# Cross attentions written out block by block, with the first one's weighting a head later and its context turns moved

## The chip, the cores and the metric

The kernel runs on one core of a Trainium2 chip. The metric is the device time of one execution in microseconds (us); lower is better. Engines: PE (TensorE, matmul and transpose), DVE (VectorE), ACT (ScalarE), POOL (GpSimd) and SP (SyncE, which here only issues DMAs). Each engine runs its own instruction stream in order and waits for the others through semaphores.

## The reference

Two layers over 128 latent rows `x` of width 256. Each layer is a cross attention to a context of 12544 rows, a self attention and a routed feed-forward, each added to `x`. The change touches only the two cross attentions, both with 16 heads:

```python
# layer 0: head dim 16, masked, biases; x normalised first
q = _split_heads(query @ Wq + bq); k = _split_heads(key @ Wk + bk); v = _split_heads(value @ Wv + bv)
scores = jnp.einsum('bhqd,bhkd->bhqk', q, k) / np.sqrt(D_K)
scores = jnp.where(mask == 0, -1e12, scores)
out = jnp.einsum('bhqk,bhkd->bhqd', jax.nn.softmax(scores, axis=-1), v)   # then @ Wo + bo
...
# layer 1: head dim 64, no mask; keys and values from the context, 128 memories of x beside them
dots = jnp.einsum('bhid,bhjd->bhij', q, k) * scale
out = jnp.einsum('bhij,bhjd->bhid', jax.nn.softmax(dots, axis=-1), v)     # then @ Wo + bo
```

## The kernel before

Both cross attentions are one class, `Cross` (`L0` masked, `L1` not), and one schedule. The 12544 keys are cut into 14 blocks of 896 (7 tiles of 128). Within a block the work goes in 16 periods, one for each head `h`; each engine has a `period` function of its own that walks the same list of groups. What happens in a period of L0, in PE's order:

- `scores` (L1386): the scores of head h into PSUM `ps_s`. DVE's `maximum` (L934) adds the mask and takes the running maximum, ACT's `exps` (L783) makes the probabilities of head h in period h+1.
- `keys` (L1361, L1365), in even periods: two heads' keys turned into `kT`; ACT or DVE copies them out.
- `natural` (L1346 and the bias at L1349), in 14 of 16 periods: one tile of keys and values projected from `ctxT`; ACT copies the leading half of the digits (L756), DVE the trailing half (L907).
- `probs` (L1297): the probabilities of head h-2 turned by PE, for the heads that are not "sent"; copied out by ACT (L756) and DVE (L907).
- `factors` (L1476), in periods 3 and 11: the rescaling of the running output.
- `context` (L1334): a quarter of the next block's context turned into `ctxT`. `context_at` puts the quarters (chunk, range) = (0,0), (1,0), (0,1), (1,1) into periods 0, 2, 4 and 6.
- `weighted` (L1423), last in its period: the probabilities of four heads times their values, 56 matmuls. `weighted_at` gives the group of heads 4g to 4g+3 to period 4g+7, so to periods 7, 11, 15 and 3 of the next block. This text calls them W0 to W3.

`keys`, `natural`, `probs`, `factors` and `context` all go through three PSUM banks (`RING`), in the fixed rotation of `banks` over the 40 groups of a block. A group can start only when DVE (or ACT) has copied out the group that had its bank before; DVE and ACT copy in the order of the groups.

Ten of the 16 heads of L0 (`sent0` = 0, 1, 2, 4, 6, 8, 9, 10, 12, 14) are not turned by PE. POOL splits their probabilities into two halves (L691, L693) and SP turns them by a DMA transpose into `probsT` (L511). `weighted` waits for the transposes of its heads: W1 (heads 4 to 7) for those of heads 4 and 6. SP's order in a block (`masked_block`): the mask of the next block, the transposes of heads 0, 1, 2 and 4; then, when the last context group has been turned, the load of the context after next (L474, 896 KB), and, when that group is copied out, the store of the turned context for layer 1 (L481, 896 KB); then the transposes of heads 6, 8, 9, 10, 12 and 14.

In L1 there is no mask, no context turn and no bias, the keys are turned by DMA too, and two heads are weighted at a time.

`all_blocks` runs the 14 blocks on every engine: block 0 is written out, a device loop (`Fori`) runs over 4 passes of three blocks, and block 13 is written out (SP in L0: three passes, and the last four blocks written out). So the loop is turned from block 3 to 4, from 6 to 7 and from 9 to 10; it is entered at block 1 and left at block 13. In the loop the bounds of the waits are computed from the loop's register; in written-out blocks they are constants.

Of the kernel before, what the change touches and what calls it, by code (L numbers as in the profile page):

```python
# [18 lines left out]
NBLK = KEYS // BLK  # L19
# [10 lines left out]
class Cross:  # L30
# [67 lines left out]

    def context_at(self, h):

        r = {0: (0, 0), 2: (1, 0), 4: (0, 1), 6: (1, 1)}.get(h)
        return [] if self.kept or r is None else [("context", *r)]

    def period(self, h, kind):
# [40 lines left out]

    def weighted_at(self, h):

        return (h - 7) // self.together if (h - 7) % self.together == 0 else None

    def slot(self, m, n):  # L150

# [26 lines left out]
def perceiver(nc, a, out):  # L178
    ctx = ExitStack()
    with ctx:  # L180
# [265 lines left out]
            with eng.Fori(0, E // SLOTS - 1) as i:  # L446
                body(i + 1)

        def all_blocks(eng, body, head=1, tail=1):

            for b in range(head):
                body(b, b % 3, "first")
            with eng.Fori(0, (NBLK - head - tail) // 3) as i:
                for u in range(3):
                    body(i * 3 + (head + u), (head + u) % 3, "body")
            for b in range(NBLK - tail, NBLK):
                body(b, b % 3, "final" if b == NBLK - 1 else "body")

        block = ctx.enter_context(nc.Block())

# [2 lines left out]
        def _(sp):  # L463
# [9 lines left out]
            def ctx_load(L, b):  # L473
                sp.dma_start(ctx_nat[:, :, :], ctx_blocks[b]).then_inc(L.ctx_in, 16)  # L474

            def ctxT_store(L, b, place):

                bank, seq = place(L.context_groups()[-1])
                sp.wait_ge(L.ring_free[bank], seq)
                sp.sem_inc(sp_asked, 1)  # L480
                sp.dma_start(kept_ctxT[b], ctxT[:, :, :, :]).then_inc(ctx_stored, 16)  # L481
# [13 lines left out]
            def transpose_keys(L, half, slot, tiles, place):  # L495

                bank, seq = place(("natural", half, tiles[-1]))
                sp.wait_ge(L.ring_free[bank], seq)
                sp.sem_inc(sp_asked, 1)
                sp.dma_start_transpose(  # L500
                    kT_half[half][:, tiles[0]:tiles[-1] + 1, :, :].rearrange("p t h k -> p (t h) k"),
                    half_of_keys(L, slot, tiles)).then_inc(L.keys_in[half], 16)
# [69 lines left out]
            def masked_stream():  # L572

                bank, seq = L0.at_first(L0.context_groups()[-1])
                sp.wait_ge(L0.ring_full[bank], seq)
                ctx_load(L0, 1)
                ctxT_store(L0, 0, L0.at_first)
                all_blocks(sp, masked_block, 1, 4)

            def kept_stream():  # L580

                for tiles in ((0, 1), (2, 3), (4, 5), (6,)):
                    transpose_keys(L1, 0, 0, tiles, L1.at_first)
                all_blocks(sp, kept_block)

            w0 = (a["L0_ffn_W_in"], a["L0_ffn_W_out"])
            w1 = (a["L1_ffn_W1"], a["L1_ffn_W2"])
# [41 lines left out]
        def _(pool):  # L629
# [24 lines left out]
            def mask_convert(b, m):  # L654
                pool.wait_ge(mask_in, (b + 1) * 16)

                pool.tensor_tensor(pad[:, 1:2], headmask[:, 0:1], headmask[:, 1:2], ALU.add)
                pool.tensor_scalar(masks[m].bitcast(FP32), masks[m], 0.0, -MASKED, ALU.is_equal,
                                   ALU.mult).then_inc(mask_ready, 1)
# [22 lines left out]
            def halves(L, b, h, kind):  # L682

                n = L.sent_at(b, h)
                hi, lo = halves_of(L, h)[:, 0:BLK], halves_of(L, h)[:, BLK:2 * BLK]
                if kind != "first" or L.used_at(0, h) > L.uses_before + 1:
                    pool.wait_ge(L.sent_in[L.way_of(h)], (L.used_at(b, h) - 1) * 16)
                    pool.sem_inc(pool_asked, 1)
                pool.wait_ge(L.probs, b * HEADS + (h + 1))
                pool.sem_inc(pool_asked, 1)  # L690
                pool.tensor_copy(hi, whole(L, h)).then_inc(L.lead, 1)  # L691
                pool.wait_ge(L.lead, n)
                pool.tensor_tensor(lo, whole(L, h), hi, ALU.subtract).then_inc(L.split, 1)  # L693

            def shift_half(L, b, m, q):

                heads = slice(8 * q, 8 * q + 8)
                pool.wait_ge(L.negmax, b * HEADS + (8 * q + 8))
                pool.tensor_tensor(shift[:, heads], neg[:, m, heads], neg[:, (m + 2) % 3, heads],
                                   ALU.subtract).then_inc(L.shift, 1)  # L700

            def add_sums(L, b, q):

                heads = slice(8 * q, 8 * q + 8)
                n = b * 2 + (q + 1)
                pool.wait_ge(L.probs, b * HEADS + (8 * q + 8))
                pool.sem_inc(pool_asked, 1)
                pool.wait_ge(L.corr, n)
                pool.tensor_tensor(den[:, heads], den[:, heads], by_row(L)[:, heads, 0], ALU.mult).then_inc(L.scaled, 1)
                pool.wait_ge(L.scaled, n)  # L710
                pool.tensor_tensor(den[:, heads], den[:, heads], rowsum[:, heads], ALU.add).then_inc(L.sums, 1)

            def cross(L):
                half = len(L.sent) // 2

                def block_of_halves(b, m, kind):
                    for i, h in enumerate(L.sent):
                        if i == half and L.masked and kind != "final":
                            mask_convert(b + 1, (m + 1) % 3)
                        halves(L, b, h, kind)  # L720
                        if i == 2 and kind != "first":
                            add_sums(L, b - 1, 1)
                        if i == half + 2:
                            add_sums(L, b, 0)
                        if i % half == half - 1:
                            shift_half(L, b, m, i // half)
                    if kind == "final":
                        add_sums(L, b, 1)

                all_blocks(pool, block_of_halves)  # L730

            cross(L0)
            cross(L1)


        @block.scalar
        def _(act):
# [20 lines left out]
            def context(L, places):  # L758
                for (_, c, r), at in places:
                    leading(L, at, ctxT[:, 0, c, r * 512:(BLK if r else 512)], 384 if r else 512)  # L760
# [50 lines left out]
            def cross(L):  # L811
                context(L, [(g, L.at_first(g)) for g in L.context_groups()])
                for g in L.before:
                    if g[0] == "natural":
                        natural(L, g[1], g[1], g[2], L.at_first(g))
                if not L.crossbar:
                    keys(L, 0, L.at_first(("keys", 0)))

                def block_of_heads(b, m, kind):
                    for h in range(HEADS + (7 if kind == "final" else 0)):  # L820
                        period(L, b, m, h, kind)

                all_blocks(act, block_of_heads)

            def softmax_exps(tag, src):
                after(act, tag + ".shifted")
# [50 lines left out]
        def _(dve):  # L877
# [102 lines left out]
            def cross(L):  # L980
                context(L, [(g, L.at_first(g), i + 1) for i, g in enumerate(L.context_groups())])
                for g in L.before:
                    if g[0] == "natural":
                        natural(L, g[1], g[1], g[2], L.at_first(g), L.before.index(g) + 1)
                if not L.crossbar:
                    keys(L, 1, L.at_first(("keys", 1)))

                def block_of_heads(b, m, kind):
                    for h in range(HEADS + (7 if kind == "final" else 0)):
                        period(L, b, m, h, kind)  # L990

                all_blocks(dve, block_of_heads)

            def split_weights(parts):

# [297 lines left out]
        def _(pe):  # L1293
# [185 lines left out]
            def cross(L):  # L1479
                if L.kept:  # L1480
                    for r in range(2):
                        pe.wait_ge(ctxT_in[r], 16)
                else:
                    pe.wait_ge(L.ctx_in, 16)
                for g in L.context_groups():
                    context(L, g, L.at_first(g))
                out_of_ring(L, [L.at_first(c) for c in L.last_in_banks(L.context_groups())])
                for g in L.before:
                    if g[0] == "natural":
                        project_keys(L, g[1], g[2], L.at_first(g))  # L1490
                for x in ([] if L.crossbar else (0, 1)):
                    turn_keys(L, x, 0, L.at_first(("keys", x)), L.at_first)

                def block_of_heads(b, m, kind):
                    for h in range(HEADS + (7 if kind == "final" else 0)):
                        period(L, b, m, h, kind)

                all_blocks(pe, block_of_heads)

            def experts(tag, E, base):  # L1500
                after(pe, tag + ".comb")
# [222 lines left out]
```

## Time and profile before

| | us |
|---|---|
| median of 3 runs | 1797.57 |
| the runs | 1788.4, 1797.57, 1798.89 |
| the profiled execution | 1803.04 |
| its span, first to last instruction | 1801.3 |
| L0, first scores to the end of the last weighting | 45.7 to 655.3 |
| L1, first scores of block 0 to first scores of block 13 | 869.4 to 1556.0 |

The trace's times count from the start of the span. A group of instructions stands under its line of the kernel. "Issue" as what ended an idle stretch means that the engine waited for nothing that the trace shows. PEclk in a stretch is the granted clock of TensorE, as a share of its upper level.

### The profile page before, as it was taken

The numbers are of one execution on the slowest core, as the hardware profiler recorded it, in microseconds if no ns is written. First come the engines' busy times: TensorE is split into PE (matmuls) and PEld (weight loads), VectorE is DVE, ScalarE is ACT, GpSimd is POOL, SyncE is SP. The second block draws the span as 40 slices with busy tenths as digits, with TensorE's granted clock in tenths as the row PEclk, the third lists the DMA queues.
The fourth block names the chain that finished last, engine by engine and source line by source line (L and its number), as shares of the span: only waits on it lengthen the run. The fifth ranks groups of instructions, "written<-read, shape, count | busy, mean of one in ns | idle before, by whom it ended". The sixth has DMA issues, their size and how long they took to land.

```text
span 1801.3 us, 46968 instructions
## 1 busy us (share of the span) xinstructions
PE 1530.1 (85%) x16785; PEld 995.1 (55%) x16785; DVE 1151.5 (64%) x2577; ACT 1013.9 (56%) x2071; POOL 790.2 (44%) x746
## 2 busy tenths in 40 slices
PE   4888888888789864786899989998999999974898
PEld 2556555555556543674455545554555555553788
DVE  3778778788688845214677767776777677754100
ACT  1778677677678840221566656665666566641222
POOL 2777677677678830000344434443443443440000
PEclk9999999999999976797999999999999999996899
DMA  6678777778777770650898878988899889950476
GB/s 196 134 155 170 162 139 169 159 155 165 146 155 167 144 165 0 231 187 0 162 164 158 161 139 163 163 158 148 148 158 164 154 158 163 153 157 0 164 272 220
DMA packets 736275, 275.96 MB, mean 153 GB/s; under 512 B 667466, under 2 KB 725540, under 8 KB 735780
## 3 DMA queue, kind: packets, MB, share of 16 engines
q1 hardware_dynamic: 736036, 272.85, 71.5%
q8 instruction: 141, 2.31, 0.6%
q14 instruction: 98, 0.80, 0.1%
HBM read 92.83 MB, written 12.98 MB: 59 GB/s over the span
## 4 chain that ended last, share of the span: by engine, by line
PE 50%; issue 17%; DVE 16%; ACT 9%; DMA 7%; POOL 1%; DVEq 1%; SPq 0%; ACTq 0%; POOLq 0%
PE ps_ring L1346 12%; PE ps_o L1423 9%; PE ps_s L1386 5%; PE ps_s L1303 4%; DVE probsT L907 4%; PE ps_s L1394 3%; DMA expert_w<-in_L_ffn_W_dram 3%; PE ps_o L1533 3%; DVE vals L907 2%; PE ps_ring L1297 2%; DMA probsT<-expert_w 2%; PE ps_o L1346 2%; PE ps_o L1297 2%; ACT vals L756 2%; ACT kT L783 2%
## 5 line engine op out<-in xcount | busy, mean ns | idle before, releaser
L1346 PE MATMUL ps_ring<-w,ctxT 128*128 128x512 f16 (+1 forms) x1848 | 368.0, 336 | 25.1 <-DVE kT L921 10.8
L934 DVE CUSTOM_DVE_ANT_0 masked_s<-ps_s,pad,neg 128x896 f32<-128x896 f32 x224 | 256.9, 1147 | 66.0 <-issue 44.6
L1346 PEld LDWEIGHTS ps_ring<-w,ctxT 128*128 128x128 f16 x1848 | 162.0, 99 | 183.5 <-issue 31.6
L691 POOL CAST expert_w<-probs 128x896 f16<-128x896 f32 x112 | 104.3, 931 | 355.3 <-ACT probs L783 355.0
L783 ACT ACTIVATE probs<-masked_s,neg 128x896 f32<-128x896 f32 x224 | 233.6, 1043 | 6.4 <-DVE neg L934 4.0
L756 ACT ACTIVATE vals<-ps_ring 128x256 f16<-128x256 f32 (+1 forms) x254 | 121.1, 477 | 197.3 <-PE ps_ring L1346 165.0
L693 POOL TENSOR_TENSOR expert_w<-probs,expert_w 128x896 f16<-128x896 f32 x112 | 211.9, 1892 | 9.0
L907 DVE SCALAR_TENSOR_TENSOR vals<-ps_ring,vals 128x256 f16<-128x256 f32 (+1 forms) x254 | 137.5, 541 | 96.8 <-ACT vals L756 96.0
L1423 PE MATMUL ps_o<-probsT,vals 128*32 128x128 f16 (+1 forms) x6328 | 161.5, 224 | 34.2 <-DMA probsT<-expert_w 25.2
L1423 PEld LDWEIGHTS ps_o<-probsT,vals 128*32 128x32 f16 (+1 forms) x6328 | 139.9, 105 | 67.0 <-issue 62.5
L907 DVE SCALAR_TENSOR_TENSOR probsT<-ps_ring,probsT 128x384 f16<-128x384 f32 (+1 forms) x224 | 135.7, 616 | 12.1 <-ACT probsT L756 11.5
L1386 PE MATMUL ps_s<-kT,q 128*128 128x512 f16 x448 | 127.4, 368 | 15.0 <-issue 14.7
L783 ACT ACTIVATE kT<-masked_s,neg 128x896 f32<-128x896 f32 x112 | 117.0, 1045 | 38.0 <-DVE neg L934 24.0
L783 ACT ACTIVATE expert_w<-masked_s,neg 128x896 f32<-128x896 f32 x112 | 116.5, 1040 | 37.7 <-DVE neg L934 30.3
L1386 PE MATMUL ps_s<-expert_w,q 128*128 128x512 f16 x448 | 123.6, 358 | 11.1 <-issue 11.1
L756 ACT ACTIVATE probsT<-ps_ring 128x384 f16<-128x384 f32 (+1 forms) x224 | 118.4, 543 | 6.5 <-PE ps_ring L1297 6.5
L1076 DVE SCALAR_TENSOR_TENSOR X<-ps_o,comb,X 128x256 f32<-128x256 f32 x24 | 11.6, 484 | 165.8 <-PE ps_o L1533 165.8
L693 POOL TENSOR_TENSOR expert_w<-expert_w 128x896 f16<-128x896 f32 x56 | 105.9, 1892 | 4.5
L907 DVE SCALAR_TENSOR_TENSOR probsT<-ps_o,probsT 128x512 f16<-128x512 f32 (+1 forms) x168 | 103.5, 616 | 3.2 <-ACT probsT L756 2.0
L1303 PE MATMUL ps_s<-xT,expert_w 128*128 128x128 f32 x768 | 95.7, 285 | 9.8 <-DMA expert_w<-in_L_ffn_W_dram 5.9
L934 DVE CUSTOM_DVE_ANT_0 masked_s<-ps_s,mask_add,neg 128x896 f32<-128x896 f32 x80 | 91.5, 1148 | 16.7 <-issue 16.2
L1303 PEld LDWEIGHTS ps_s<-xT,expert_w 128*128 128x128 f32 x768 | 92.2, 200 | 17.4 <-issue 17.2
(336 smaller groups left out, 2837.7 us busy)
## 6 DMA issues: line engine op xcount, KB each, us to landing
expert_w<-in_L_ffn_W_dram SPq DMA_DIRECT2D x32, 1024.0 KB, 6.9
third<-in_ctx_dram SPq DMA_DIRECT2D x14, 896.0 KB, 6.3
kept_ctxT<-ctxT SPq DMA_DIRECT2D x14, 896.0 KB, 8.9
expert_w<-in_L_ffn_W_in_dram SPq DMA_DIRECT2D x8, 1024.0 KB, 4.9
expert_w<-in_L_ffn_W_out_dram SPq DMA_DIRECT2D x8, 1024.0 KB, 7.2
ctxT<-kept_ctxT SPq DMA_DIRECT2D x14, 512.0 KB, 4.7
ctxT<-kept_ctxT SPq DMA_DIRECT2D x14, 384.0 KB, 4.0
probsT<-expert_w SPq DMA_TRANSPOSE x168, 3.8
```

The lines of the kernel that those rows point to most:

```text
L691: pool.tensor_copy(hi, whole(L, h)).then_inc(L.lead, 1)
L693: pool.tensor_tensor(lo, whole(L, h), hi, ALU.subtract).then_inc(L.split, 1)
L756: act.activation(dst, src, ACT.Copy, scale=scale).then_inc(L.high, 1)
L783: act.activation(whole(L, k), masked_s[:, k % 2, :], ACT.Exp, bias=neg[:, m if h >= 0 else (m + 2) % 3, k:k + 1], scale=-1.0, accum_out=ro ...
L907: dve.scalar_tensor_tensor(out=dst, in0=src, scalar=scale, in1=lead, op0=ALU.mult, op1=ALU.subtract).then_inc(L.ring_free[bank], 1)
L934: dve.tensor_tensor_reduce(masked_s[:, n, :], ps_s[:, 1024 * n:1024 * n + BLK], added, 1.0 if L.masked else -1.0, neg[:, (m + 2) % 3, h:h ...
L1297: ins = pe.transpose(dst[:, t * P:(t + 1) * P], src[:, t * P:(t + 1) * P], ident[:, :])
L1303: ins = pe.matmul(dst, lhs(c), rhs(c), start=c == 0, stop=c == chunks - 1)
L1346: ins = pe.matmul(dst, ctxT[:, x, c, t * P:(t + 1) * P], w16[:, c, y, half * w:(half + 1) * w], start=i == 0, stop=i == len(passes) - 1 an ...
L1386: ins = pe.matmul(dst[:, t0 * P:t1 * P], q16[:, h, 0, :], kT_half[h // 8][:, t0:t1, h % 8, :] if L.crossbar else kT[:, x % 4, t0 * P:t1 * ...
L1394: ins = pe.matmul(dst[:, t0 * P:t1 * P], q16[rows_of, h, 1, :], kT_half[h // 8][rows_of, t0:t1, h % 8, :], start=False, stop=True)
L1423: ins = pe.matmul(ps_o[k * L.width:(k + 1) * L.width, start:start + P], stationary(L, L.slot(m, half), t, head, v), probsT[:, head % L.slo ...
```

## The change

`all_blocks` loses its device loop: all 14 blocks are written out, on every engine and in both cross attentions. In L0 alone (`masked`) `weighted_at` goes from seven periods behind to eight: W0, W1, W2 and W3 go to the ends of periods 8, 12, 0 of the next block and 4 of the next block. The four context groups go from periods 0, 2, 4 and 6 to 1, 2, 6 and 7. The rotation of the banks follows the new list of groups.

```diff
     def context_at(self, h):
 
-        r = {0: (0, 0), 2: (1, 0), 4: (0, 1), 6: (1, 1)}.get(h)
+        r = {1: (0, 0), 2: (1, 0), 6: (0, 1), 7: (1, 1)}.get(h)
         return [] if self.kept or r is None else [("context", *r)]
...
     def weighted_at(self, h):
 
-        return (h - 7) // self.together if (h - 7) % self.together == 0 else None
+        late = 8 if self.masked else 7
+        return (h - late) // self.together if (h - late) % self.together == 0 else None
...
-        def all_blocks(eng, body, head=1, tail=1):
-
-            for b in range(head):
-                body(b, b % 3, "first")
-            with eng.Fori(0, (NBLK - head - tail) // 3) as i:
-                for u in range(3):
-                    body(i * 3 + (head + u), (head + u) % 3, "body")
-            for b in range(NBLK - tail, NBLK):
-                body(b, b % 3, "final" if b == NBLK - 1 else "body")
+        def all_blocks(body):
+
+            for b in range(NBLK):
+                body(b, b % 3, "first" if b == 0 else "final" if b == NBLK - 1 else "body")
...
-                all_blocks(sp, masked_block, 1, 4)
+                all_blocks(masked_block)
...
-                all_blocks(sp, kept_block)
+                all_blocks(kept_block)
...
-                all_blocks(pe, block_of_heads)
+                all_blocks(block_of_heads)
```

POOL, ACT and DVE call `all_blocks` in the same way.

## Rows read from the trace of the kernel before

**Rows 1.** The page, part 1: busy us, share of the span, instructions.

```profile
PE 1530.1 (85%) x16785; PEld 995.1 (55%) x16785; DVE 1151.5 (64%) x2577; ACT 1013.9 (56%) x2071; POOL 790.2 (44%) x746
```

**Rows 2.** Windows, L0, period 15 to period 3: blocks 2-3, then the three turns.

```profile
core 0: us, PE busy (x) PEld busy (x) DVE busy (x) ACT busy (x) POOL busy (x), PEclk, DMA share, GB/s
...
170.42:182.21 11.79, 10.53 (x145) 7.31 (x145) 10.29 (x26) 9.14 (x20) 6.62 (x7) 1.00 0.61 143
211.36:229.66 18.30, 12.84 (x145) 8.53 (x145) 10.43 (x24) 9.47 (x20) 6.91 (x7) 0.81 0.44 88
346.08:363.84 17.76, 12.25 (x146) 8.25 (x146) 10.44 (x26) 9.27 (x20) 6.76 (x7) 0.81 0.42 88
479.33:497.18 17.85, 11.89 (x146) 8.01 (x146) 10.44 (x26) 9.28 (x20) 6.59 (x7) 0.90 0.38 82
```

**Rows 3.** Windows, L1, period 15 to period 2: blocks 0-1, 2-3, then three turns.

```profile
912.32:922.57 10.25, 9.97 (x124) 5.45 (x121) 8.71 (x18) 7.24 (x15) 5.65 (x8) 1.00 0.74 118
1016.07:1026.32 10.25, 9.97 (x123) 5.44 (x122) 8.74 (x18) 7.24 (x15) 5.66 (x8) 1.00 0.60 112
1067.96:1083.41 15.45, 11.56 (x123) 5.70 (x120) 8.74 (x18) 7.22 (x15) 5.63 (x8) 0.89 0.53 98
1228.81:1245.84 17.03, 12.90 (x124) 6.51 (x121) 8.85 (x18) 7.54 (x15) 6.13 (x8) 0.80 0.53 89
1391.21:1406.78 15.57, 11.70 (x123) 6.31 (x121) 8.83 (x18) 7.45 (x15) 5.78 (x8) 0.89 0.53 97
```

**Rows 4.** Windows, L0: blocks 1 to 12 together, then blocks 2 and 12 alone.

```profile
88.57:612.59 524.02, 454.89 (x6417) 304.81 (x6409) 421.98 (x1033) 398.14 (x817) 388.06 (x336) 0.96 0.76 158
...
133.04:174.06 41.02, 36.70 (x543) 24.71 (x535) 35.11 (x87) 33.17 (x69) 32.35 (x28) 1.00 0.83 170
...
573.03:612.59 39.56, 36.63 (x543) 24.68 (x535) 35.08 (x87) 33.07 (x69) 32.35 (x28) 1.00 0.69 145
```

**Rows 5.** Waits of PE in 85:656 (L0): for whom, us in total, times, longest.

```profile
PE ps_o L1423 <- DMA probsT<-expert_w: 22.8, 13, 2.7
...
PE ps_ring L1346 <- DVE kT L921: 10.6, 13, 0.8
PE ps_ring L1361 <- DVE vals L907: 9.1, 23, 0.4
```

**Rows 6.** The chain that ended last, block 1: transpose of head 6, then W1.

```profile
111.23 9.17 DMA probsT<-expert_w
...
120.53 1.68 PE ps_o L1423 x56
```

**Rows 7.** Timeline of block 2: start, us, engine, line, operation, [idle before, releaser].

```profile
150.09 0.55 PE L1334 MATMUL ps_ring<-ident,third 128*128 128x128 f32 x3
...
152.53 0.40 SPq L474 DMA_DIRECT2D third<-in_ctx_dram  x1
...
153.19 0.44 SPq L481 DMA_DIRECT2D kept_ctxT<-ctxT  x1
...
155.75 16.89 SPq L511 DMA_TRANSPOSE probsT<-expert_w  x5
...
163.77 0.96 PE L1423 MATMUL ps_o<-probsT,vals 128*32 128x128 f16 x56 [1.20 <-DVE vals L907]
...
173.16 0.96 PE L1423 MATMUL ps_o<-probsT,vals 128*32 128x128 f16 x56
...
175.06 0.23 PE L1361 MATMUL ps_ring<-ident,vals 128*128 128x128 f16 x1 [0.45 <-DVE probsT L907]
```

**Rows 8.** Timeline of block 12: head 6's transpose on SP, PE from W1 to period 13.

```profile
595.75 2.18 SPq L511 DMA_TRANSPOSE probsT<-expert_w  x1
...
602.49 0.96 PE L1423 MATMUL ps_o<-probsT,vals 128*32 128x128 f16 x56
603.38 0.55 PE L1386 MATMUL ps_s<-kT,q 128*128 128x512 f16 x2
...
604.43 0.55 PE L1386 MATMUL ps_s<-kT,q 128*128 128x512 f16 x2
```

More of the change, by code:

```diff
@@ L728, in block_of_halves @@
                         add_sums(L, b, 1)
-                all_blocks(pool, block_of_halves)
+                all_blocks(block_of_halves)
             cross(L0)
@@ L821, in block_of_heads @@
                         period(L, b, m, h, kind)
-                all_blocks(act, block_of_heads)
+                all_blocks(block_of_heads)
             def softmax_exps(tag, src):
@@ L990, in block_of_heads @@
                         period(L, b, m, h, kind)
-                all_blocks(dve, block_of_heads)
+                all_blocks(block_of_heads)
             def split_weights(parts):
@@ L1496, in block_of_heads @@
                         period(L, b, m, h, kind)
-                all_blocks(pe, block_of_heads)
+                all_blocks(block_of_heads)
             def experts(tag, E, base):
```

## Prediction

> **What bounds the kernel now.** First the page's engine line [rows 1]: PE is busy for 85% of the span, DVE for 64%, ACT for 56%. That is an average over stages with different limits, and the change lives in two stages, so I read those by windows. In L0 a block takes 524.02 / 12 = 43.67 us on average, but 41.02 in block 2 and 39.56 in block 12, with the same work on every engine: PE 36.7 and 36.6 us, DVE 35.1 both times, ACT 33.2 and 33.1 [rows 4]. No engine fills such a block; three nearly full engines wait for each other, and the blocks differ in waits alone. In L1 a quiet stretch has PE busy for 9.97 of 10.25 us [rows 3]: PE is the bound there and only a stall can be taken away.
>
> The stalls are of three kinds. (1) At the loop's turns all engines stand still: the stretch from period 15 to period 3 takes 11.79 us inside a pass, but 17.8 to 18.3 us across a turn, and PEclk drops from 1.00 to 0.81 or 0.90 [rows 2]; in L1 10.25 us against 15.5 to 17.0 [rows 3]. (2) W1 in L0 waits for the DMA transpose of head 6: in block 1 that transpose lands 9.17 us after its issue and W1 starts 0.13 us later [rows 6]; 13 such waits cost 22.8 us of PE [rows 5]. (3) PE waits for a bank of the ring that DVE has not yet copied out, 10.6 us in 13 waits of one kind and 9.1 in 23 of another [rows 5].
>
> **The change, part 1: the loop goes.** Three turns in each attention disappear. L0: 18.30 + 17.76 + 17.85 - 3 x 11.79 = 18.5 us [rows 2]. L1: 15.45 + 17.03 + 15.57 - 3 x 10.25 = 17.3 us [rows 3]. Together 35.8 us, the lower clock after each stall included, since the windows hold it. That written-out code itself runs no slower is in the rows too: the stretch from written-out block 0 into the loop takes 10.25 us, the same as one inside a pass (the first two rows of [rows 3]), and block 12, the last before the loop is left, shows no stall in [rows 4]. The loop's register work for the waits lies in the sequencers' slack: the same stretch is not shorter where bounds are constants. So I count nothing for it. L1 has no other edit: its blocks keep the order of today.
>
> A page speaks against this part. In the Trainium skill, "Advanced Engine Details and Errata", section "Control Flow Timing", a compare-and-branch costs about 108 ns. By that figure six turns would be worth 0.7 us, an estimate from that page, and the sum below would be 1784 us. The rows show 5 to 7 us at each turn, and the measurement decides.
>
> **Part 2: W1 a period later, the context later too.** W1 now stands after the scores and the keys of period 12. In block 12, where W1 does not wait, those take 604.43 - 603.38 = 1.05 us [rows 8], so PE reaches W1 1.05 us later, at block start + 30.5 us in place of 602.49 - 573.03 = 29.5 [rows 4, 8]. If head 6 landed when it lands now, most of the wait would be gone: in block 2 W1 starts at 163.77 - 133.04 = 30.7 [rows 4, 7].
>
> But the landing moves as well. The last context group leaves period 6 (150.09) for the end of period 7, roughly where W0 stands now. I worked that place out by laying the block's matmuls in the new order with their durations from the trace: it is turned by about block start + 20.7 in place of 17.6. SP issues the context load when the group is turned. Now that is at 152.53, start + 19.5, late because SP is still busy with head 4's transpose [rows 7]; then it would be about + 20.9, so 1.4 us later. The store follows the copy out, now + 20.2, then some + 22.6. Head 6's transpose is behind both on SP: now issued at + 22.7, limited by POOL; then at + 23.1, limited by SP, 0.45 us later [rows 7]. Behind it on SP stand the transposes of heads 8, 9, 10, 12 and 14, whose consumers (W2, W3) have moved later by a period, so these wait for nobody new. PE's wait for a loaded context and ACT's for a stored one sit in period 1 now; both transfers were issued some 21 us before that block began (174.06 - 152.53) [rows 4, 7], so neither is felt. The last context group is copied out by about + 22.6, and the first projection that reads it is in period 9, after W0 in period 8, at about + 24; a copy that slips by more than 1.4 us would stop PE there.
>
> How much later does it land? If its own issue counts, 0.45 us. If the two 896 KB transfers ahead of it count, 1.4 us: block 12 loads no context, and there the transpose has landed within 602.49 - 595.75 = 6.7 us [rows 8], against 163.77 - 155.75 = 8.0 in block 2 [rows 7]. So the landing moves by 0.5 to 1.4 us, the wait of W1 changes by -0.6 to +0.4 us a block, and I take the middle, -0.1. The rule that leans to the late end: the Trainium skill, "DMA: Bandwidth & Descriptors", section "Queues, rings and completion order", says that descriptors of one issuing engine are consumed in ring order on each DMA engine. By it the transpose stays behind load and store and W1 waits 0.4 us longer; that is rival B.
>
> What is queued behind W1 changes too. Today the scores of head 12 stand behind the waiting W1, and DVE and ACT run dry with them. After the change they are issued before W1, so DVE's maximum and ACT's exponentials of head 12 run under the wait, and the ring waits of periods 13 to 15 shrink. Bounds: nothing, or all ring waits of two kinds, (10.6 + 9.1) / 13 = 1.5 us a block [rows 5]. In my layout of the block the waits of periods 14 and 15 fall by about 0.8, which I take.
>
> **Part 3: W2 and W3 out of the end of periods 15 and 3, the contexts moved.** W2 (0.96 us) stands today between the turning of head 13's probabilities and the keys of period 0, which need the same bank [rows 7]. It covers DVE's copy, and even so PE waits 0.45 us there. With W2 behind the keys this cover is gone, and the wait grows by 0.9 us; that is the loss I expect to see. Against it, period 2's keys no longer follow their bank's last user at once (the context group takes a turn in between), period 6's come in another bank, and period 7's projection arrives after more PE work. Bounds: a loss of 0.9, or a gain of the 1.5 above less 0.9. My layout gives back 0.8, so -0.1 net, which I round to nothing. On ACT and DVE the four copies of the context only change places in their queues. The additions to the output (DVE, periods 5 and 13) still come a period after W3 and W1. W0 in period 8 waits for heads 0 to 2, issued long before. The final block still ends with head 14's transpose, so the tail stays.
>
> **The sum.** Per block of L0 -0.1 - 0.8 - 0.1 = -1.0 us, in 13 blocks -13 us. With the turns: -35.8 - 13 = -49 us. The profiled execution (1803.04 us, span 1801.3 and 1.7 around it) would be 1754; the median of the runs stands 5.5 us lower, so I predict 1797.57 - 49 = 1749 us.
>
> **The rivals.**
>
> A, the forecast: all turns gain, L0 blocks gain about 1 us each. 1738 to 1760 us. Chance 0.50.
>
> B: the context transfers carry the landing of head 6 with them, and W1 waits as long as now or longer. For it: the 8.0 against 6.7 us. Against: the transpose is issued only 0.45 us later, and head 4's transpose no longer shares the DMA engines with the load. Per block +0.4 - 0.8 - 0.1 with the ring giving back half is about 0, and up to +1 where the lower clock follows (W1 took 1.68 us after the long wait of block 1, 0.96 in block 2 [rows 6, 7]). 13 blocks: -5 to +13, so 1757 to 1775 us. Chance 0.26.
>
> C: W1 does not wait any more. Taking a turn's 18.5 us off, blocks 1 to 12 average (524.02 - 18.5) / 12 = 42.1 us, block 12 has 39.56 [rows 4]; the difference, 2.6 us, is W1's wait and the lower clock after it. 11 of 13 blocks' worth to all of it, 28 to 33 us, less what part 3 may take back: 1727 to 1738 us. For it: no block then falls to the lower clock. Chance 0.16.
>
> D, slower than before: W1 becomes so late that it eats the turns' gain. The point: 35.8 / 13 = 2.8 us a block to lose the gain, 4.1 to be 1% slower, so head 6 landing 1.05 + 4.1 = 5.2 us later than in block 2, about 13 us after its issue. The longest on the chain is 9.17 [rows 6]. At that point the time is 1816 us or more. Chance 0.03.
>
> E, the turns don't gain: each engine would stall in written-out code as it does at a turn, since the stall belongs to the third block's state and not to the jump. Against: entry and exit of the loop cost nothing [rows 3, 4]. 1797.57 - 13 = 1785 us. Chance 0.05. The figure of "Control Flow Timing" in the Trainium skill leads to the same place.
>
> **How the numbers follow.** Likeliest is A, 1749 us, 1738 to 1760 on its own. The range 1731 to 1770 leaves out half of C, the top of B, and D and E. About 1% is what a measurement of this kernel can tell from no change, 18 us: faster (under 1779.6) are A, B and C, 0.92; within 1% is E, 0.05; slower is D, 0.03.
>
> **What would show it.** Blocks of L1 all alike, with no stretch over 10.3 us from period 15 to 2, PEclk 1.00 throughout. In L0 no idle "issue" between blocks 3 and 4, 6 and 7, 9 and 10. The keys of period 0 waiting about 1.3 us for DVE's copy of head 13. SP's context load about 20.9 us into a block, W1 starting 31.2 to 32.2 us into it, after the scores of head 12. If stalls of 3 to 5 us recur between blocks, part 1 is wrong; if W1 starts by 30.6 without a wait, C holds; if it starts after 32.5 and at half clock, B.

## The result and the profile after

The changed kernel takes 1773.16 us (median of 4 runs, 1770.54 to 1774.3) against 1796.51 for the kernel before in the same comparison: a ratio of 0.9876, 95% interval 0.9842 to 0.9909. It is faster, by 23 us or 1.2%. I had said 49 us, 1749 us in a range of 1731 to 1770: half of the gain did not come, and the time lies above the range.

The profiled execution took 1774.3 us with a span of 1772.6. The line of the engines' busy times, as in [rows 1]:

```profile
PE 1515.5 (85%) x16785; PEld 990.7 (56%) x16785; DVE 1153.3 (65%) x2577; ACT 1020.2 (58%) x2071; POOL 791.0 (45%) x746
```

Windows of the kernel after, columns as in [rows 2]. First L0, period 15 to period 3: blocks 2-3, then where the three turns were. Then L1, period 15 to period 2: a quiet place and a former turn [rows 3]. Then L0's blocks 1 to 12 together, and blocks 2, 3 and 12 alone [rows 4]:

```profile
core 0: us, PE busy (x) PEld busy (x) DVE busy (x) ACT busy (x) POOL busy (x), PEclk, DMA share, GB/s
174.96:187.30 12.34, 10.52 (x145) 7.31 (x145) 10.26 (x25) 9.37 (x20) 6.36 (x6) 1.00 0.44 108
216.44:228.78 12.34, 10.51 (x145) 7.32 (x145) 10.26 (x25) 9.38 (x20) 6.77 (x7) 1.00 0.78 155
344.13:356.48 12.35, 10.52 (x145) 7.32 (x145) 10.27 (x25) 9.38 (x20) 6.72 (x7) 1.00 0.60 128
470.00:482.35 12.35, 10.52 (x146) 7.31 (x146) 10.27 (x25) 9.38 (x20) 6.36 (x6) 1.00 0.55 134
...
899.92:910.16 10.24, 9.96 (x124) 5.44 (x121) 8.65 (x18) 7.31 (x15) 5.65 (x8) 1.00 0.62 118
1055.72:1065.96 10.24, 9.96 (x123) 5.44 (x121) 8.65 (x18) 7.31 (x15) 5.64 (x8) 1.00 0.76 110
...
91.01:597.85 506.84, 442.12 (x6411) 299.27 (x6409) 425.31 (x1033) 404.59 (x817) 388.72 (x337) 0.99 0.77 163
132.85:177.44 44.59, 38.11 (x536) 25.51 (x534) 35.45 (x87) 33.72 (x69) 32.38 (x29) 0.96 0.84 161
177.44:218.93 41.49, 36.54 (x537) 24.78 (x535) 35.44 (x87) 33.72 (x69) 32.41 (x29) 1.00 0.78 160
556.36:597.85 41.49, 36.54 (x537) 24.79 (x535) 35.45 (x87) 33.72 (x69) 32.40 (x29) 1.00 0.59 143
```

Three things are to be seen. The stalls of the turns are gone: the former turns take exactly what the quiet place takes, at the upper clock. Block 12, which had no wait on a DMA before either, takes 41.49 us in place of 39.56, with PE busy for 36.5 us in place of 36.6: the 1.9 us more are new waits. And blocks 1 to 12 together went from 524.02 to 506.84, 17.2 us, which is less than the 18.5 that I had put down for the turns alone. So the new order of L0 gave nothing. Block 2, longer than its neighbour by 3.1 us, shows what a late W1 costs: W1 waits 1.51 us for its transpose there, and PE is then busy 1.57 us longer for the same work, at a granted clock of 0.96 over the block.

The two spans differ by 28.7 us, more than the medians, since the profiled execution of the kernel before was slower than its median. Where the 28.7 us come from, by the first scores of each part in both traces: L0's first scores come at 48.75 in place of 45.74 (+3.0); from there to block 13's, 549.10 in place of 566.85 (-17.75); from there to L1's first scores, 259.17 in place of 256.84 (+2.3); L1's blocks 0 to 12, 669.96 in place of 686.61 (-16.65); the rest +0.35.

PE's waits after, in L0 (79 to 598 us): line waited at, for whom, us in total, times, longest, as in [rows 5].

```profile
PE ps_ring L1357 <- DVE probsT L903: 16.6, 12, 1.4
PE ps_ring L1357 <- DVE vals L903: 11.5, 13, 0.9
PE ps_o L1357 <- DVE vals L903: 8.4, 12, 0.7
PE ps_ring L1342 <- DVE kT L917: 8.2, 12, 0.7
PE ps_o L1419 <- DMA probsT<-expert_w: 4.6, 7, 1.5
```

The lines have moved by four: `weighted` is L1419 and the keys' first turn L1357. W1's wait for the transpose fell from 22.8 us to 4.6, as hoped. But the keys now wait 36.5 us in all, three times a block; before, all the waits of that line came to 15.7 us (the 9.1 of [rows 5], and 4.4 and 2.2 in two smaller groups).

Timeline of PE in block 3, which starts at 177.44 (columns as in [rows 7]), cut to the keys of periods 0, 4 and 12, the weightings W2, W3 and W1 behind them, and the last context group:

```profile
179.37 0.23 PE L1357 MATMUL ps_ring<-ident,vals 128*128 128x128 f16 x1 [1.39 <-DVE probsT L903]
...
180.96 0.96 PE L1419 MATMUL ps_o<-probsT,vals 128*32 128x128 f16 x56
...
190.40 0.22 PE L1357 MATMUL ps_o<-ident,vals 128*128 128x128 f16 x1 [0.70 <-DVE vals L903]
191.05 0.96 PE L1419 MATMUL ps_o<-probsT,vals 128*32 128x128 f16 x56
...
200.06 0.55 PE L1330 MATMUL ps_ring<-ident,third 128*128 128x128 f32 x3 [0.31 <-DVE vals L903]
...
210.60 0.22 PE L1357 MATMUL ps_ring<-ident,vals 128*128 128x128 f16 x1 [0.89 <-DVE vals L903]
...
211.26 0.96 PE L1419 MATMUL ps_o<-probsT,vals 128*32 128x128 f16 x56
```

Each of these keys waits for DVE, and each time a weighting of 0.96 us that could have filled the wait stands behind it in the same period. The code says why: the keys of periods 4 and 12 are the first of a half of the heads, and they read the tile projected in the period before, so they wait until DVE has copied that out.

```python
if x * L.heads_per_turn % 8 == 0:
    half = x * L.heads_per_turn // 8
    out_of_ring(L, [block(("natural", half, TILES - 1))])
```

SP in the same block:

```profile
200.63 0.38 SPq L470 DMA_DIRECT2D third<-in_ctx_dram  x1
201.82 0.33 SPq L477 DMA_DIRECT2D kept_ctxT<-ctxT  x1
202.33 14.47 SPq L507 DMA_TRANSPOSE probsT<-expert_w  x4
```

The load is issued 23.2 us into the block, the store 24.4, head 6's transpose 24.9. W1 starts at 33.8, without a wait here.

### The profile page after: what moved, and what is told of

Its sections match the earlier page's. It is cut to its first block, busy times and chain, and to the rows that moved or that the text cites. A ratio compares the mean times of both kernels' runs of the same rounds, so it can differ in the third digit from the quotient of the medians.

```text
span 1772.6 us, 42808 instructions
## 1 busy us (share of the span) xinstructions
PE 1515.5 (85%) x16785; PEld 990.7 (56%) x16785; DVE 1153.3 (65%) x2577; ACT 1020.2 (58%) x2071; POOL 791.0 (45%) x746
## 4 chain that ended last, share of the span: by engine, by line
PE 54%; DVE 18%; issue 9%; ACT 9%; DMA 9%; SPq 1%; POOL 0%; DVEq 0%; POOLq 0%
PE ps_ring L1342 12%; PE ps_o L1419 10%; PE ps_s L1382 6%; DVE probsT L903 5%; PE ps_s L1299 4%; DMA probsT<-expert_w 4%; PE ps_ring L1293 3%; DVE vals L903 3%; PE ps_s L1390 3%; DMA expert_w<-in_L_ffn_W_dram 3%; PE ps_o L1529 3%; PE ps_o L1342 3%; ACT vals L752 2%; ACT probsT L752 2%; ACT kT L779 2%
## 5 line engine op out<-in xcount | busy, mean ns | idle before, releaser
L1419 PE MATMUL ps_o<-probsT,vals 128*32 128x128 f16 (+1 forms) x6328 | 162.4, 224 | 15.7 <-DMA probsT<-expert_w 7.6
L1419 PEld LDWEIGHTS ps_o<-probsT,vals 128*32 128x32 f16 (+1 forms) x6328 | 140.6, 105 | 44.0 <-issue 32.3
L903 DVE SCALAR_TENSOR_TENSOR probsT<-ps_ring,probsT 128x512 f16<-128x512 f32 (+1 forms) x238 | 146.3, 629 | 26.0 <-ACT probsT L752 24.7
L752 ACT ACTIVATE probsT<-ps_ring 128x512 f16<-128x512 f32 (+1 forms) x238 | 126.7, 551 | 16.3 <-PE ps_ring L1293 16.2
L687 POOL CAST mask_add<-probs 128x896 f16<-128x896 f32 x28 | 26.1, 931 | 170.7 <-ACT probs L779 170.7
```

The lines of the kernel that those rows point to most:

```text
L752: act.activation(dst, src, ACT.Copy, scale=scale).then_inc(L.high, 1)
L903: dve.scalar_tensor_tensor(out=dst, in0=src, scalar=scale, in1=lead, op0=ALU.mult, op1=ALU.subtract).then_inc(L.ring_free[bank], 1)
L1419: ins = pe.matmul(ps_o[k * L.width:(k + 1) * L.width, start:start + P], stationary(L, L.slot(m, half), t, head, v), probsT[:, head % L.slo ...
```

## The experiments

The theory after the result: the turns gave what I had said; the new order costs 10 to 17 us, by covers taken from the keys (a cover is work that PE does in a time in which it would otherwise wait) and by the later context. The rivals: written-out code costs something of its own, or the later context alone makes W1 wait. Ratios are to the kernel before on the same chip. A "block" is one of L0's blocks 1 to 12, by the first scores of each; its "floor" is the least time that each of the 16 periods took in those blocks, added up: 38.94 us before, 41.45 after.

**The two halves apart.** First the loop alone taken away: the changed kernel with the contexts and the weighting as before.

```diff
-        r = {1: (0, 0), 2: (1, 0), 6: (0, 1), 7: (1, 1)}.get(h)
+        r = {0: (0, 0), 2: (1, 0), 4: (0, 1), 6: (1, 1)}.get(h)
...
-        late = 8 if self.masked else 7
+        late = 7
```

> Only the loop is gone; weighting and context stand as before. Theory 1 (the written-out code gives all the 35.8 us that the turns cost, and the new order loses some 7 to 12 us): 1797 - 36 = 1761 us, 1756 to 1767. Rival (written-out code gives only the 23 to 29 us seen, and the new order is neutral): 1769 to 1774 us.

Measured: 1756.28 us, ratio 0.9773 (0.9733 to 0.9812), 42 us less. Blocks 1 to 12 take 498.38 us, with a floor of 38.92 a block, L1's blocks 669.95. W1 waits as before:

```profile
PE ps_o L1419 <- DMA probsT<-expert_w: 22.9, 12, 2.8
```

Then the new order alone, in the old loop: the kernel before with the two edits the other way round.

> The loop stays; only the weighting goes to eight behind and the context turns to periods 1, 2, 6 and 7. Theory 1 (the new order loses: 3.0 us ahead of L0's first scores, about 2.3 us behind block 13, blocks about even): 1802 to 1811 us. Rival (the order is neutral): 1794 to 1800 us.

Measured: 1806.46, ratio 1.0050 (1.0033 to 1.0068): slower by 8 us in the medians, floor 41.42. So the change is two edits of opposite signs. Written out, the new order costs 1773.16 - 1756.28 = 17 us (18 by the two ratios, whose intervals don't meet). Why the loop shows only half of that stays open. The turns are cheaper with the new order: from period 15 to period 3 they take 15.68, 16.86 and 16.74 us in this trace, against 12.58 in a quiet place, which makes 11.5 us in place of the 18.5 that I read from [rows 2]. But this trace is of the slowest of the eleven runs (1821.51 us), so it can't be said how much of the difference that is.

**The order's two parts apart.** The changed kernel with the contexts back in periods 0, 2, 4 and 6 (weighting eight behind), and with `late = 7` (contexts moved).

> Written out, weighting eight behind, context turns in periods 0, 2, 4 and 6 as before. Theory 1 (weighting no longer covers the copy that the keys of periods 0, 4 and 12 wait for): undisturbed L0 blocks of about 41.5 us again, W1 no longer waits since load and store leave early, the 3.0 us ahead of L0 come back: 1763 to 1771 us. Rival (the moved context turns alone cost the gain): blocks of 39.6 us and 1738 to 1748 us.

> Written out, weighting seven behind as before, context turns in periods 1, 2, 6 and 7. Theory 1: the undisturbed block stays near 39.6 us since the covers are there, but load and store leave SP later, so W1 in period 11 waits longer than before the change (landing later by 2 us): L0 blocks of 42.5 to 44.5 us, 1768 to 1790 us. Rival (the moved context turns cost nothing): 1758 to 1764 us, as with written-out code alone.

Measured: 1760.10 (0.9800, 0.9763 to 0.9837) and 1771.6 (0.9856, 0.9816 to 0.9896). The first came out just under the 1763 to 1771 that I had expected, the second inside its range, with shorter blocks than the 42.5 to 44.5 expected. So the moved contexts cost 13 to 15 us; the 2 to 4 of the later weighting are within the noise, since the intervals of the runs with and without it overlap. With the contexts in their old places the later weighting does what it should: no wait for the DMA is left in blocks 1 to 12, and ten of these twelve blocks take 41.21 or 41.22 us. It pays for that at the keys:

```profile
PE ps_ring L1357 <- DVE probsT L903: 18.0, 13, 1.4
PE ps_ring L1357 <- DVE vals L903: 10.7, 12, 0.9
PE ps_o L1357 <- DVE vals L903: 8.4, 12, 0.7
```

The floor is 41.18 there; the blocks gain 41.53 - 41.35 = 0.2 us on average against the kernel that is only written out: what the wait of W1 gave, the keys took. With `late = 7` the floor stays low (39.28) and W1 waits about as long as without the moved contexts, 21.8 us in blocks 1 to 11 against 20.1 (all waits of W1, whatever the trace puts them down to). So the longer wait that I had expected there did not come. A block takes 42.16 us; against the kernel that is only written out the floors are 4 us more in 12 blocks, and the first scores come 2.7 us later.

**The covers.** In the changed kernel the weighting goes right behind the scores of its period, ahead of the keys; then the same with the contexts in their old places.

```diff
                     scores(L, b, h, kind)
+                if group is not None and L.masked:
+                    weighted(L, b, m, h, group)
                 for g in groups:
...
-                if group is not None:
+                if group is not None and not L.masked:
                     weighted(L, b, m, h, group)
```

> The changed kernel with one edit: in L0 the weighting stands right behind the scores of its period, ahead of that period's keys. The theory that the lost cover sets the block (keys of periods 0, 4 and 12 wait for DVE's copy, 0.7 to 1.4 us each): PE's waits at the keys' line fall from 36 to some 15 us, undisturbed L0 blocks from 41.5 to 38.9 to 39.8 us; but PE reaches W1 some 3 us earlier while head 6 lands as late as now, so its DMA wait comes back: 1758 to 1774 us. Rival (the later context turns hold DVE's queue up and set the block): 41.5 us stays the shortest block and the keys' waits stay near 36 us.

> Written out, weighting eight behind but right behind the scores of its period, context turns in periods 0, 2, 4 and 6. Theory: covers kept and head 6 landing early, so W1 waits less than in the kernel with written-out code alone (one head's scores later): L0 blocks of 39.3 to 40.8 us, 1738 to 1752 us. Rival (as for the kernel before it): blocks of 41.2 us, 1760 us.

Measured: 1764.64 (0.9823, 0.9786 to 0.9861) and 1751.10 (0.9750, 0.9716 to 0.9783). The floor falls from 41.45 to 39.31 and from 41.18 to 38.96. The first one's waits:

```profile
PE ps_o L1419 <- DMA probsT<-expert_w: 21.7, 12, 2.9
...
PE ps_ring L1357 <- DVE probsT L903: 6.4, 13, 0.5
```

The lost covers are worth 2.1 to 2.2 us a block, 26 to 27 us in 12 blocks. But only 9 us came out each time, since W1 is early again and waits for the transpose (17.0 us in 12 waits in the second kernel): it had waited in the keys' place.

To part the covers I put only W1 and W3 ahead (`h % 8 == 4`), those of the keys of periods 12 and 4, with the transpose of head 6 issued early (below) so that no DMA wait hides the gain.

```diff
+                if group is not None and L.masked and h % 8 == 4:
+                    weighted(L, b, m, h, group)
...
-                if group is not None:
+                if group is not None and not (L.masked and h % 8 == 4):
```

> The changed kernel with head 6's transpose ahead of load and store (its blocks were 41.48 us without any DMA wait), and W3 and W1 alone ahead of the keys of periods 4 and 12; W2 stays behind those of period 0. Theory (three separate covers): the waits at the keys' line that name DVE's value copies (11.5 + 8.4 us) fall to a few us, the one that names DVE's copy of the probabilities (16.6 us) stays; block 41.48 - 1.2 to 1.6 = 39.9 to 40.3 us, 1742 to 1750 us. Rival (only one cover counts, the rest is passed on to the next wait): block above 41 us or below 39.5 us.

Measured: 1748.62 (0.9736, 0.9720 to 0.9752) against 1762.27 with the early transpose alone. The floor is 40.25, 1.2 lower. The waits at these two keys are nearly gone, that of period 0 stays:

```profile
PE ps_ring L1357 <- DVE probsT L903: 18.7, 14, 1.4
...
PE ps_o L1357 <- DVE vals L903: 2.3, 13, 0.2
PE ps_ring L1357 <- DVE vals L903: 2.2, 12, 0.2
```

So of 2.1 us a block 1.2 belong to the covers of periods 4 and 12 and, by difference, the other 0.9 to that of period 0, which was not put back alone.

**SP's order.** Head 6's transpose ahead of the context's load and store, in the written-out kernel with the old order, and in the changed kernel.

```diff
-                for h in (0, 1, 2, 4):
+                for h in (0, 1, 2, 4, 6):
                     transpose_probs(L0, b, h, kind)
...
-                for h in (6, 8, 9, 10, 12, 14):
+                for h in (8, 9, 10, 12, 14):
```

> Written out with the order of before, and one edit on SP: the transpose of head 6 is issued ahead of the context load and store. If the two transfers ahead of it are what makes head 6 late: its landing some 3.5 to 4.5 us after issue, no DMA wait at W1, L0 blocks of 38.9 to 39.6 us, no lower clock in blocks 1 to 12: 1724 to 1735 us. Rival (head 6 is late because POOL splits it late, or the load and store slow a later transpose down instead): the wait stays or moves to W2, 1745 to 1757 us.

> The changed kernel with the same one edit on SP. Theory (the changed kernel has two losses, lost cover and a rest of DMA wait): the DMA wait goes, every L0 block is 41.5 us: 1760 to 1766 us. Rival (the DMA wait is most of what was missed): 1748 us or less.

Measured: 1743.69 (0.9715, 0.9677 to 0.9752) and 1762.27 (0.9823, 0.9786 to 0.9860). In the first, head 6's transpose lands 3.5 us after its issue in blocks 1 to 11, in place of 7.6 to 9.6 in the kernel that is only written out, and W1 waits no more (period 11 takes its least, 2.56 us, in every block). But W2 now waits in period 15 for the transposes that stand behind the two transfers. Both together save 12.6 us, and the time came out between what the two theories gave:

```profile
PE ps_o L1419 <- DMA probsT<-expert_w: 13.2, 11, 2.2
```

In the second no DMA wait is left and ten of blocks 1 to 12 take 41.48 or 41.49 us: the floor of the new order, seen bare.

**Put together.** Weighting eight behind and ahead of the keys, old contexts, head 6 early; then the store of the turned context also behind the transposes of heads 8, 9 and 10:

```diff
                         ctx_load(L0, b + 2)
+                for h in (8, 9, 10):
+                    transpose_probs(L0, b, h, kind)
+                if kind != "final":
                     ctxT_store(L0, b + 1, lambda g: L0.at(b, g))
-                for h in (8, 9, 10, 12, 14):
+                for h in (12, 14):
```

> Written out, context turns of before, weighting eight behind but right behind its period's scores, and head 6's transpose ahead of load and store on SP. Theory: covers kept, no DMA wait at W1, and W2 a period later than where the swap alone made it wait: L0 blocks of 39.0 to 39.6 us, 1728 to 1738 us. Rival (the wait only moves on to W2 again): 1741 to 1750 us.

> As the kernel before it, but the context store goes behind the transpose of head 10 and the load stays behind that of head 6. Theory: W2's transposes are not held up either, L0 blocks of 39.0 to 39.3 us: 1728 to 1735 us, or the same as the kernel before it if nothing waits there. Rival (the late store holds the next block's context copy): blocks of 40 us and more, a wait in period 0.

Measured: 1736.62 (0.9681, 0.9665 to 0.9697) and 1728.98 (0.9633, 0.9617 to 0.9649). The first still waits 7.4 us for transposes, and its blocks, 39.67 us on average, are just over what I had expected. The last is 65 us under the kernel before and 44 under the changed one. Windows of its block 2:

```profile
125.52:164.73 39.21, 36.54 (x536) 24.89 (x534) 34.92 (x87) 32.97 (x69) 32.34 (x29) 1.00 0.78 173
```

Eleven of its blocks 1 to 12 take this 39.20 or 39.21 us. To see what the later weighting gives in it, the same order on SP with the weighting seven behind, as before the change:

> Written out, weighting seven behind and context turns as before the change, and SP's order of the fastest kernel so far (load behind head 6's transpose, store behind head 10's). If the order of the transfers is the whole of the DMA wait, the later weighting is worth nothing: L0 blocks of 38.9 to 39.3 us, 1724 to 1731 us. Rival (seven behind is too tight for head 10's transpose and W2 still waits, so eight behind earns its place): blocks of 39.5 us or more, 1733 to 1745 us.

Measured: 1730.38 (0.9633, 0.9589 to 0.9678), blocks 39.23 us on average against 39.24. With SP's order mended the later weighting is worth nothing: it was one of two remedies for the same wait, and the dearer one.

## Why the prediction was wrong, step by step

The step that failed is the -1.0 us a block that parts 2 and 3 gave to the new order of L0. Against the kernel that is only written out, the order costs (506.83 - 498.38) / 12 = 0.7 us a block, which is a low figure, since that trace is of the slowest of four runs; it also costs 2 to 3 us ahead of block 0. The single steps:

**Part 1, the turns, was right.** L1 gave 16.65 us where I had 17.3. Written out alone, L0's blocks 1 to 12 gave 524.0 - 498.4 = 25.6 where I had 18.5, and the whole 42 where I had 35.8. 19 of the 25.6 lie in the stretch that I read. Part of the rest is period 7, whose least time is 0.23 us shorter without the loop (3.87 against 4.10); with the new order it is 0.22 (3.82 against 4.04). So "I count nothing" for what the loop costs inside a pass was some 3 us too little; whether the loop's registers do it was not tried. Rival E is out. The gain of 1.2% is on the side to which I gave 0.92.

**"PE reaches W1 1.05 us later, at block start + 30.5" failed, and here the sum broke.** W1 starts at + 33.8 in block 3, with no wait. The 3.3 us between are these: W2 has moved from the end of the block before into this one, ahead of W1 (0.96), which I did not add; the keys of period 0 wait 1.39 in place of the 0.45 of [rows 7] (0.94); those of period 4 wait 0.70 and those of period 12 wait 0.89. That is 3.5, less a little given back elsewhere.

**Part 3 named one lost cover of three.** The keys of period 0 came as said: "about 1.3 us", measured 1.39. That the keys of periods 4 and 12 had covers too, W3 and W1 themselves, I missed, although I had read those keys as mere time to pass: block 12 [rows 8] shows them at 1.05 us with the scores, because W1 stood ahead of them. The runs put this at 1.2 us a block.

**"My layout gives back 0.8", taken twice, did not come.** Both gains, of the ring waits in part 2 and in part 3, were read from a layout, somewhat above the middle of their bounds, and not from rows. Head 12's scores do go ahead of W1, but the block's floor rose by 2.5 us (38.94 to 41.45) all the same. Against the kernel that is only written out, periods 13 to 15 together became 1.3 us shorter on average (6.9 in place of 8.2), of which 0.96 is W2, which went from there: 0.3 where part 2 took 0.8. The moved contexts alone, to which part 3 gave the other 0.8, raise the floor by 0.4 (39.28 against 38.92).

**The wait of W1 shrank much more than "-0.1".** Above its floor a block takes (506.83 - 12 x 41.45) / 12 = 0.8 us, against (524.01 - 12 x 38.94) / 12 = 4.7 before, and (498.38 - 12 x 38.92) / 12 = 2.6 in the kernel that is only written out. So the order took 1.8 us a block away, W1's wait for the most part, and put 2.5 us on the floor in its place, 2.1 of it lost covers. That is the 0.7 a block which stands where I had -1.0.

**The landing moved by 3.0 us, not by 0.5 to 1.4.** In blocks 1 to 11 head 6 lands 31.1 us into the block before the change and 34.1 after it (medians of the landings in the traces). The last context group is turned by + 23.2 in block 3 in place of the + 20.7 of my layout, the load goes at + 23.2 (I said + 20.9), head 6's transpose at + 24.9 (I said + 23.1): W2 and the waits of the keys of periods 0 and 4 stand ahead of these too. The wait of W1 shrank all the same, since PE reaches W1 4.3 us later, 33.8 in place of 29.5, and so by more than the landing moved. What the two transfers cost the transpose I had also put too low. From block 12 [rows 8] I could only read that it lands within 6.7 us of its issue; in the trace it lands there after 4.0 us, against 7.6 to 9.4 in blocks 1 to 11.

**The moved contexts cost the most, 13 to 15 us, and the sum had them at next to nothing.** With the weighting eight behind, they make blocks 1 to 12 longer by 506.83 - 496.15 = 10.7 us. The load goes at + 23.2 in place of + 20.7 and head 6 lands at 34.1 in place of 32.5 (medians), while W1 is reached at about 33.5 without the move and 33.8 with it. So without the move W1 mostly comes after the landing and doesn't wait in blocks 1 to 11, and with it W1 waits 5.3 us there (again all its waits). Behind the longest of these waits PE is slower for a while, as in block 2 above. Some 3 us of the 10.7 are the floor, 41.45 in place of 41.18. What the contexts cost besides the 10.7 lies at the start of L0, below.

Rival B's 1757 to 1775 holds the measured time, but not for B's reason, so that is luck: its W1 waits as long as now, and the measured one waits 5.3 us in blocks 1 to 11 in place of 20.4. Rival C, with no wait at W1, came nearer to what W1 does; it left out what the later place costs at the keys.

**Two terms were not in the sum at all: the start and the end of L0.** The new places of the contexts change the rotation of the banks. Before block 0, where the four groups stand alone, three of them now share a bank. PE's timeline of the kernel after, ahead of the first scores:

```profile
25.67 1.12 PE L1330 MATMUL ps_o<-ident,third 128*128 128x128 f32 x4 [1.32 <-DVE q L1117]
28.27 0.90 PE L1330 MATMUL ps_o<-ident,third 128*128 128x128 f32 x3 [1.48 <-DVE ctxT L903]
30.35 1.11 PE L1330 MATMUL ps_o<-ident,third 128*128 128x128 f32 x4 [1.17 <-DVE ctxT L903]
31.26 0.84 PE L1330 MATMUL ps_ring<-ident,third 128*128 128x128 f32 x3
```

The second and the third wait for the copy of the one before them in `ps_o`. The projections behind them start at 33.43 us in place of 31.41, and the first scores come 3.0 us later. All five other kernels with the contexts moved start at 47.6 to 51.1 us and all seven with the old ones at 45.9 to 46.8, so this is the contexts' doing. From block 13 to L1 it takes 2.3 us more. W3 has a period more to go, but that this is the cause is not shown: the same stretch takes 254.2 to 259.9 us in the kernels with the weighting seven behind and 255.5 to 264.5 in those with eight, and I did not part that term further.

The sum with the measured terms, by the profiled executions: turns and loop -23.6 in L0 and -16.65 in L1; the order +5.9 in L0's blocks 0 to 12 against the run without it; start +3.0, end +2.3, rest +0.4: -28.7. That run without the order was the slowest of its four in its profile (1765.63 against a median of 1756.28), so 5.9 is a low figure: with start and end these terms make 11 us, where the medians put the cost at 17.

## What to carry to other kernels

Before an instruction is moved, ask of the place that it leaves what ran under it: list the waits of the next group on that engine with the code's own conditions, since a wait of zero in the trace may be one that this instruction fills. A wait for a DMA was cheapest to cure here where the DMA is issued: moving one transpose ahead of two transfers and one store behind three more took nearly all of the wait away and cost PE's order nothing, while a later use of the data bought the same with waits elsewhere. Changing the list of groups of a rotation changes who shares a buffer everywhere, in the prologue too, so lay out its start and its end as well as its steady state.

## What the runs showed of the hardware

Written-out code did not move more instruction bytes in this program, but fewer. The trace holds 42808 instruction records in place of 46968, and the two queues of the kind "instruction" (queue, packets, MB, share) went from 2.31 and 0.80 MB

```profile
q8 instruction: 141, 2.31, 0.6%
q14 instruction: 98, 0.80, 0.1%
```

to 2.10 and 0.50 MB after the change:

```profile
q8 instruction: 128, 2.10, 0.5%
q14 instruction: 61, 0.50, 0.1%
```

And a transpose issued behind two 896 KB transfers on the same queue lands later than one issued ahead of them. Head 6's transpose took 7.6 to 9.4 us from issue to landing in blocks 1 to 11 of the kernel before, 4.0 in block 12, where only the store stands ahead of it, and 3.5 where it was issued ahead of both, with the weighting where it was. In block 2 of the kernel before, the load landed 25.4 us into the block, the store 29.0 and the transpose 30.6. With the store moved behind three more transposes too, and the weighting seven behind, PE's waits for transposes came to 1.2 us in all, 3 of them. The order of these landings agrees with the Trainium skill, "DMA: Bandwidth & Descriptors", section "Queues, rings and completion order", on descriptors consumed in ring order; how much of the delay is the order and how much the shared bandwidth, these runs don't part.
